# A two-layer transformer on eight cores: one product moved ahead of a gated unit, one halved around transposes, the first rows of x loaded in two parts

## The chip, the cores and the metric

The kernel runs as one program on the 8 cores of one Trainium2 chip. The metric is the device time of the slowest core, in microseconds (us). Before the change it is 299.88 us, the median of 3 runs (299.8 to 299.98).

## What is computed

Input x is 2 sequences of 1024 tokens with 128 features, all in float32. Each layer is x + attention(norm(x)) + ffn(norm(x)); the reference, cut to what matters here:

```python
def layer(x, attn, ffn):
    xn = (x - mean(x)) / sqrt(var(x) + 1e-5)
    return x + attn(xn) + ffn(xn)

# layer 0, attention: its own norm, q and k with rotation, gates and running sums, causal softmax
x2  = softmax(mask(q @ k.T)) @ v @ out_W + out_b + xn
att = x2 + gelu(norm(x2) @ mlp_W1 + mlp_b1) @ mlp_W2 + mlp_b2      # 128 -> 512 -> 128
# layer 0, ffn: ternary weights, 128 -> 512 -> 512 -> 512 -> 128
h   = silu((xn @ w1.T) * s1) * ((xn @ w2.T) * s2)
h   = gelu((h @ h1.T) * t1); h = gelu((h @ h2.T) * t2)
y   = (h @ w3.T) * w3_s
# layer 1: attention over 16 heads behind a convolution over tokens; ffn with its own
# attention over 16 heads, a router, and 8 experts (128 -> 512 -> 128), the best two gated
```

## The kernel before

**Tiling.** Four cores share a sequence. Each computes layer 0 for the whole sequence (1024 rows) and layer 1's queries for its own 256. The sequence is handled in two blocks of 512 rows (n or s = 0, 1), each of 4 tiles of 128 (BT = 4). Hidden sizes of 512 are 4 chunks of 128 (FC = 4, index k).

**Units.** The work on a block beside the attention is cut into units (kind, n, k): z (both input products of the ffn for chunk k, the silu on ScalarE, the product of both halves on VectorE: "the gated unit"), h1 and h2 (its hidden layers), y (its closing product), qk, gate, clock, p, v, turn (the attention's inputs), x2 (statistics and normalisation ahead of the attention layer's MLP), mt (transposes of those normalised rows), m1 and m2 (the MLP's two products). Each engine has a function unit(kind, n, k) with its own share. Block 0's y adds into x_tok (L476, L479). Block 0's m2 is 4 row tiles of 4 chunk products each; VectorE adds them into x_tok (L490) and goes on to the statistics and normalisation for layer 1.

**Order.** It is written out by hand in lists (L84 to L92). FIRST and EARLY run ahead of the first attention. BESIDE has a pair of lists for each round qt of that attention (rows qt*128 to qt*128+127). On TensorE a round is scores(qt + 1), the first list, turn_probs(qt) (transposes of the probabilities), the second list, weigh(qt) (product with v). TAIL follows the last round. VectorE and ScalarE run the same lists in the same order, each in a queue of its own, between their softmax steps. On ScalarE (L1496 ff.), in round 2, the first unit of BESIDE[2][0] that has a share there comes ahead of exps_0(3), the softmax row of the next round (L1482), which is followed by probs_turned(2) (L1489), the copy of turned probabilities. A change of function between silu, gelu and exp is a table load on ScalarE (L1344). On VectorE, in round 2, peak(3), keep(1) and invert(1) (a reciprocal of 128x512, L549) come ahead of BESIDE[2][0].

**Banks.** unit_banks() (L100) deals PSUM banks to the units by rotation in the order of the lists: banks 2 to 7 early, 5 to 7 from round 0 on. A unit waits until the last reader of its bank is done. z takes two banks, one freed by its silu (sil_done), one by VectorE's product (glu_done); y, mt, m1 and m2 take one. In the order before, z(1,1) has banks 7 and 5 (5 is free after z(1,0)'s silu), y(0,0) bank 6, z(1,2) banks 7 and 5 (free after z(1,1)'s silu and product), z(1,3) banks 6 and 7 (free after y's product with w3_s and after z(1,2)'s silu). In the tail mt(1,0) has bank 7, m2(0,0) bank 5, m1(1,1) bank 7 (free after mt's copy), m1(1,2) bank 5 (free after m2's addition).

**Start.** SP issues every load in one queue: x0 (rows of block 0, 256 KB), x1, the constants with the identity for transposes, weights. VectorE takes statistics of 4 tiles (L390, L393), ScalarE takes the root (L1351, function root), VectorE inverts and normalises (L414, L416). The same is done for block 1, then again on the normalised rows of both blocks (first_norm, L407, L398), as the attention has a norm of its own. TensorE runs WARM_UP = 15 products of zeros (L955), turns block 0's rows (turn_xn, L961), runs WARM_LATER = 5 more products of zeros (L966), then z(0,0) (L836), the transposes of block 1, z(0,1), z(0,2), the transposes for the attention, and EARLY from z(0,3) on. z(0,3) has the banks of z(0,0) and waits for its silu and product. ScalarE runs, in this order, root 1 (block 0), root 2 (block 1), xn_turned(0) (the copy of block 0's transposed rows, L1406), roots 3 and 4 on the normalised rows, the table load for silu, xn_turned(1), the silu of z(0,0) and z(0,1) (L1372), and so on.

Of the kernel before, what the change touches and what calls it, by code (L numbers as in the profile page):

```python
# [24 lines left out]
P = 128  # L25
D = 128
# [6 lines left out]
BT = 4  # L33
# [37 lines left out]
TABLES = dict(exp=6, gelu=10, silu=18, sqrt=3)  # L71

WARM_UP = 15
WARM_LATER = 5

# [2 lines left out]
def parts(kind, n, first=0, end=FC):  # L80
    return [(kind, n, k) for k in range(first, end)]
# [4 lines left out]
         + [("v", 0, 0), ("v", 1, 0)] + parts("h1", 0, 0, 2) + [("turn", 0, 0)] + parts("h1", 0, 2, 3) + [("qk", 1, 0)]  # L86
         + parts("h1", 0, 3) + parts("h2", 0, 0, 1))
BESIDE = ((parts("h2", 0, 1, 2), parts("h2", 0, 2, 3)), ([("turn", 1, 0)] + parts("h2", 0, 3, 4), parts("z", 1, 0, 1)),
          ([("z", 1, 1), ("y", 0, 0)], parts("z", 1, 2, 3)), ([], parts("h1", 1, 0, 3) + [("fold", 0, 0)]),
          ([("x2", 0, 0)] + parts("h1", 1, 3, 4), parts("h2", 1, 0, 1)), (parts("h2", 1, 1, 2), parts("h2", 1, 2, 3)),  # L90
          (parts("h2", 1, 3, 4), [("mt", 0, 0)] + parts("m1", 0, 0, 1)))
TAIL = (parts("m1", 0, 1) + [("x2", 1, 0), ("y", 1, 0)], [("mt", 1, 0), ("m2", 0, 0)] + parts("m1", 1), [("m2", 1, 0)])  # L92
EARLY_BANKS, LATER_BANKS = range(2, 8), range(5, 8)


# [4 lines left out]
def unit_banks():  # L100


    readers = {"qk": ("qk_scaled", "qk_scaled"), "gate": ("zg_kept",), "p": ("zp_kept",), "clock": ("zc_kept",),
               "v": ("v_kept",), "turn": ("q_kept", "k_kept"), "z": ("sil_done", "glu_done"), "h1": ("h1_done",),
               "h2": ("h2_done",), "y": ("y_done",), "x2": (), "mt": ("m_t_kept",), "m1": ("m1_done",),
               "m2": ("m2_kept",), "vw": ("vw_kept",), "fold": ("fold_kept",)}
    early = FIRST + EARLY
    later = [u for pair in BESIDE for units in pair for u in units] + [u for units in TAIL for u in units]
    later.insert(later.index(("z", 1, 2)) + 1, BEHIND)
    fixed = {("qk", 0, 0), ("qk", 1, 0), ("turn", 0, 0), ("y", 1, 0)}  # L110
    banks, read, at = {}, {0: ("n1_t_kept", 2), 1: ("n1_t_kept", 2)}, 0
    for u in early + later:
        kind, n, k = u
        count = FC * n + k + 1 if kind in ("z", "h1", "h2", "m1") else n + 1
        turn = (0, 1) if u in fixed else EARLY_BANKS if u in early else LATER_BANKS
        banks[u] = []
        for m, name in enumerate(readers[kind]):
            bank = turn[(m if u in fixed else at) % len(turn)]
            at += u not in fixed
            banks[u].append((bank, read.get(bank)))  # L120
            read[bank] = name, count
        if u == early[-1]:
            taken_over = {bank: read[bank] for bank in range(LATER_BANKS[0])}
    return banks, taken_over
# [27 lines left out]
def offsets(widths):  # L152
    at, n = {}, 0
    for name, w in widths:
# [10 lines left out]
ROWS = ["out_b", "mlp_b2", "w3_s", "bo", "l1g", "l1b", "l2g", "l2b"]  # L165
CST, CSTN = offsets((("ident", P), ("mask", P), ("sel_o", VW), ("sel_den", VW), ("rank", EXP), ("pick", CHUNKS), ("ones", 1)))
ROT, ROTN = offsets((("cos", KT * D), ("sin", KT * D)))
NDMA = dict(x0=1, x1=1, cst=1, rot=1, cols=1, rows=len(ROWS), w0=1, wfz_a=1, wfz_b=1, wfh1=1, wfh2=1, w1=1, sel_k=1, sel_q=1, we1=2, we2=2,
            be2=1)


# [29 lines left out]
def build(nc, t, out):  # L201
    ctx = ExitStack()
    with ctx:
# [180 lines left out]
        def _(dve):  # L384
# [34 lines left out]
            x_of = [lambda j, s=s: x_tok[:, tile(s * BT + j)] for s in range(2)]  # L419
            xn_of = [lambda j, s=s: xn_tok[:, tile(s * BT + j)] for s in range(2)]  # L420
            n1_of = [lambda j, s=s: stage1[:, s, tile(j)] for s in range(2)]
            for s in range(2):
                dve.wait_ge(landed[f"x{s}"], 16)
                stats(s, x_of[s], "var_ready")
                start_norm(s, s + 1)
            for s in range(2):
                dve.wait_ge(S["xn_ready"], BT * (s + 1))
# [396 lines left out]
        def _(pe):  # L824
# [58 lines left out]
            def unit(kind, n, k=0):  # L883
# [3 lines left out]
                        pe.wait_ge(S[last_read[0]], last_read[1])  # L887
                if kind == "x2":
                    return
                bank = BANKS[kind, n, k][0][0]  # L890
                xt = stage_t[:, n, :]
                if kind in ("qk", "gate", "p", "clock", "v"):
# [20 lines left out]
                elif kind in ("gate", "p", "clock"):  # L913
                    mm(ps[:, bank, :], w0[:, W0[kind]:W0[kind] + D], xt, start=True, stop=True).then_inc(
                        S[kind + "_psum"], 1)
                elif kind == "turn":
                    pe.wait_ge(S["rope_ready"], n + 1)
                    for m, (b, _) in enumerate(BANKS[kind, n, k]):
                        ins = turn(b, lambda j: qk1[:, n, tile(2 * j + m)])
                    ins.then_inc(S["rope_t_psum"], 1)  # L920
                elif kind == "z":
                    pe.wait_ge(landed["wfz_a"], 16)
                    if k >= FC // 2:
                        pe.wait_ge(landed["wfz_b"], 16)
                    pe.wait_ge(S["xn_t_kept"], n + 1)
                    z(n, k, [b for b, _ in BANKS[kind, n, k]])
                elif kind == "h1":
                    pe.wait_ge(landed["wfh1"], 16)
                    hidden("h1", hid0[n], k, bank, "h1_ready", "glu_done", FC * n)
                elif kind == "h2":  # L930
                    pe.wait_ge(landed["wfh2"], 16)
                    hidden("h2", h1, k, bank, "h2_ready", "h1_done", FC * n)
                elif kind == "y":
                    pe.wait_ge(S["h2_done"], FC * (n + 1))
                    last(bank, h2, w3, "y_ready", BT // 2 if n else 0)
                elif kind == "mt":
                    pe.wait_ge(S["m_n"], n + 1)
                    turn(bank, lambda j: stage1[:, n, tile(j)]).then_inc(S["m_t_psum"], 1)
                elif kind == "m1":
                    pe.wait_ge(S["m_t_kept"], n + 1)  # L940
                    at = W0["m1"] + k * P
                    mm(ps[:, bank, :], w0[:, at:at + P], stage_t[:, n, :], start=True, stop=True).then_inc(  # L942
                        S["m1_ready"], 1)
                elif kind == "m2":
                    if n:
                        pe.wait_ge(S["p_t_kept"], KT)
                        last_rows(bank, 3)
                    else:
                        pe.wait_ge(S["m1_done"], FC)
                        last(bank, mlp_h[0], w0[:, W0["m2"]:W0["m2"] + HID], "m2_ready")  # L950


            pe.wait_ge(S["consts"], 2)
# [382 lines left out]
        def _(act):  # L1336
# [59 lines left out]
                    unit(*u)  # L1396


            table("sqrt")
            act.wait_ge(S["consts"], 1)  # L1400
            for s in range(2):
                root(s, s + 1)

            def xn_turned(s):
                act.wait_ge(S["xn_t_psum"], s + 1)
                fn(xn_t[:, blk(s)], ps[:, s, :], ACT.Copy).then_inc(S["xn_t_kept"], 1)  # L1406

            xn_turned(0)
            for s in range(2):
                root(s, 2 + s + 1)  # L1410
            table("silu")
# [81 lines left out]
            for qt in range(KT - 2):  # L1493
# [1 line left out]
                    decay_exp(1)  # L1495
                    units(BESIDE[qt][0][:1])  # L1496
                if qt == 2:
                    units(BESIDE[qt][0][:1])
                exps_0(qt + 1)
                if qt not in (1, 2):  # L1500
                    units(BESIDE[qt][0])
# [248 lines left out]
        def _(sp):  # L1750
# [2 lines left out]

            xv = t["L0_attn_x"].rearrange("(n p) d -> p n d", p=P)
            xt3 = x_tok.rearrange("p (n d) -> p n d", d=D)
            for s in range(BLOCKS):
                load(f"x{s}", xt3[:, s * BT:(s + 1) * BT, :], xv[:, s * BT:(s + 1) * BT, :])
            load("cst", cst[:, :], t["consts"])

            def load_gates(name, first, end):  # L1760
# [181 lines left out]
```

## Time and profile before

| what | value |
|---|---|
| median of 3 runs | 299.88 us |
| profiled execution, its time | 299.73 us |
| its span, slowest core (core 7) | 297.9 us |
| spans of the 8 cores | 296.9 to 297.9 us |
| TensorE matmuls busy on core 7 | 280.4 us, 94% |
| VectorE, ScalarE, GpSimd busy | 64%, 64%, 19% |
| granted TensorE clock, mean by core | 0.995 to 1.000 |

The span runs from the first to the last instruction of a core. The profiled time is 1.8 us longer. In all rows below, times are us from the span's start, except those called ns. PE is TensorE, PEld its weight loads, DVE is VectorE, ACT is ScalarE, POOL is GpSimd, SPq is the queue of SP in which loads are issued. "[0.69 <-ACT big L1406]" behind a row says that the engine stood idle for 0.69 us ahead of it, and that the instruction of line 1406 on ScalarE ended that. "<-issue" is idle time for which the profile shows no releaser. x4 behind a row merges four instructions of one kind in a row. TensorE's products are pipelined, so that a group's recorded end overlaps with the next group's start by some 0.15 us when there is no wait between them.

### The profile page before, as it was taken

To read this page: it belongs to the slowest core of one execution; us is meant where nothing else is said; L and a number is where in the kernel's file an instruction comes from. 1 tells how busy PE (TensorE), PEld (TensorE's weight loads), DVE (VectorE), ACT (ScalarE), POOL (GpSimd) and SP (SyncE) were. 2 spreads that over 40 slices of the span, in tenths; PEclk is the share of its full clock that TensorE was granted. 3 is DMA by queue.
4 is the path that set the end of the run, shared out by engine and by line. 5 is a ranking of instruction groups with operands and counts; after the bars stand their busy time and mean duration, and the time that the engine had idled before them with its cause. 6 is when DMAs were issued, how large, how long until landed. Compare 5 with 4: busy or idle time off the path is not lost.

```text
span 297.9 us, 4703 instructions; the slowest of 8 cores (296.9 to 297.9 us)
## 1 busy us (share of the span) xinstructions
PE 280.4 (94%) x1720; PEld 159.4 (53%) x1720; DVE 192.0 (64%) x360; ACT 190.7 (64%) x353; POOL 57.7 (19%) x96
## 2 busy tenths in 40 slices
PE   8999999989999999999799899999999899989993
PEld 3455554537545556787455434343344444459993
DVE  2967994989705401336997798887889983514215
ACT  2379876676626447426486367777779699984442
POOL 0093060030003603116001847110110120000000
PEclk9999999999999999999999999999999999999999
DMA  5994201000000000000126661047100000000000
GB/s 135 308 316 51 103 0 53 0 0 2 0 0 21 34 0 0 3 0 0 31 78 116 118 211 51 9 81 221 17 0 4 3 0 3 0 0 2 0 3 18
DMA packets 13495, 14.85 MB, mean 50 GB/s; under 512 B 5400, under 2 KB 10016, under 8 KB 13088
## 3 DMA queue, kind: packets, MB, share of 16 engines
q1 hardware_dynamic: 13472, 14.55, 18.8%
q8 instruction: 14, 0.23, 0.3%
q14 instruction: 9, 0.07, 0.1%
HBM read 13.06 MB, written 1.44 MB: 49 GB/s over the span
## 4 chain that ended last, share of the span: by engine, by line
PE 66%; DVE 18%; ACT 9%; issue 3%; DMA 1%; POOL 1%; DVEq 0%; ACTq 0%; POOLq 0%
PE ps L845 12%; PE ps L1163 8%; PE ps L1185 6%; DVE neg_m L676 6%; ACT qk L1598 6%; PE ps L1198 6%; PE ps L1260 5%; PE ps L836 5%; PE ps L1318 4%; PE ps L850 4%; PE ps L1012 3%; PE ps L990 3%; PE ps L942 1%; PE ps L1002 1%; DMA big<-in_L_attn_x 1%
## 5 line engine op out<-in xcount | busy, mean ns | idle before, releaser
L1598 ACT ACTIVATE qk<-ps 128x512 f32<-128x512 f32 (+1 forms) x128 | 73.5, 600 | 21.5 <-PE ps L1185 20.7
L676 DVE TENSOR_REDUCE neg_m<-ps 128x1 f32<-128x1024 f32 x64 | 75.8, 1220 | 10.4 <-PE ps L1163 10.1
L845 PE MATMUL ps<-we,wf 128*128 128x512 f32 x128 | 57.1, 594 | 0.0
L845 PEld LDWEIGHTS ps<-we,wf 128*128 128x128 f32 x128 | 23.5, 190 | 25.3 <-issue 24.9
L1344 ACT ACT_TABLE_LOAD x23 | 29.5, 1283 | 1.1 <-PEq L1935 0.7
L1185 PE MATMUL ps<-qslot,kslot 128*128 128x256 bf16 x128 | 24.4, 275 | 0.4 <-DMA qslot<-m_t 0.4
L1185 PE MATMUL ps<-qk,kslot 128*128 128x256 bf16 x128 | 23.0, 275 | 0.4
L1185 PEld LDWEIGHTS ps<-qslot,kslot 128*128 128x128 bf16 x128 | 10.0, 97 | 20.6 <-ACT qk L1598 9.9
L1198 PE MATMUL ps<-qk,wf 128*32 128x256 f32 x256 | 20.5, 390 | 0.0
L1634 ACT ACTIVATE qk<-ps,cols 128x256 f32<-128x256 f32 x32 | 12.8, 474 | 11.8 <-PE ps L1260 11.7
L1163 PE MATMUL ps<-kslot,qk 128*128 128x512 bf16 x64 | 19.1, 380 | 1.2 <-DVE neg_m L676 1.1
L1163 PE MATMUL ps<-kslot,qslot 128*128 128x512 bf16 x64 | 18.9, 380 | 0.8 <-DVE neg_m L676 0.7
L836 PE MATMUL ps<-big,wf 128*128 128x512 f32 x32 | 15.3, 604 | 2.7 <-issue 2.0
L799 DVE SCALAR_TENSOR_TENSOR stage<-ps,gates,stage 128x128 f32<-128x128 f32 x14 | 4.3, 346 | 19.0 <-PE ps L1318 19.0
L1726 POOL CAST m_split<-neg_m 128x8 bf16<-128x8 f32 x8 | 1.5, 189 | 77.4 <-DVE neg_m L676 77.4
L1260 PE MATMUL ps<-stage_t,we 128*128 128x256 f32 x64 | 16.4, 389 | 0.0
L593 DVE TENSOR_REDUCE nm<-ps 128x1 f32<-128x128 f32 (+7 forms) x8 | 6.1, 758 | 15.8 <-PE ps L992 15.7
L1318 PEld LDWEIGHTS ps<-we,qk 128*128 128x128 f32 x128 | 15.3, 192 | 0.3
L1318 PE MATMUL ps<-we,qk 128*128 128x128 f32 x128 | 15.4, 275 | 0.0
L1185 PEld LDWEIGHTS ps<-qk,kslot 128*128 128x128 bf16 x128 | 9.7, 98 | 10.5 <-ACT qk L1598 5.1
L1260 PEld LDWEIGHTS ps<-stage_t,we 128*128 128x128 f32 x64 | 11.2, 190 | 2.0 <-issue 0.4
L1198 PE MATMUL ps<-qk,big 128*32 128x256 bf16 x128 | 9.4, 283 | 1.9 <-ACT qk L1598 0.7
(241 smaller groups left out, 446.7 us busy)
## 6 DMA issues: line engine op xcount, KB each, us to landing
we<-in_L_ffn_We SPq DMA_DIRECT2D x2, 1024.0 KB, 7.7
wf<-in_wf SPq DMA_DIRECT2D x1, 1280.0 KB, 16.8
rot<-in_rot SPq DMA_DIRECT2D x1, 1024.0 KB, 12.0
wf<-in_wf SPq DMA_DIRECT2D x1, 1024.0 KB, 14.8
w<-in_w SPq DMA_DIRECT2D x1, 960.0 KB, 9.6
kp_dram<-big SPq DMA_DIRECT2D x12, 64.0 KB
kslot<-kp_dram SPq DMA_DIRECT2D x2, 384.0 KB, 6.0
w<-in_w SPq DMA_DIRECT2D x1, 580.0 KB, 14.3
```

The costliest lines, as they stand in the source:

```text
L676: v.tensor_reduce(neg_m[:, g % 2, at:at + 1], pair, AX.X, ALU.max, negate=True).then_inc(S["ring_free"], 1)
L836: ins = mm(ps[:, b, :], wf[:, WF[w] + fc * P:WF[w] + (fc + 1) * P], xn_t[:, blk(n)], start=True, stop=True)
L845: ins = mm(ps[:, bank, :], wf[:, at:at + P], src[:, blk(fc)], start=fc == 0, stop=fc == FC - 1)
L850: ins = mm(ps[:, bank, tile(j)], src[:, fc * BLK + j * P:fc * BLK + (j + 1) * P], weights[:, fc * D:(fc + 1) * D], start=fc == 0, stop=fc ...
L1163: ins = mm(ps[:, bank + f, :], qslot[a][:, own_slot(h), tile(qt)], kslot[a][:, h // 2, blk(f)], start=True, stop=True)
L1185: ins = mm(ps[:, score_bank(n), pair * OWN:(pair + 1) * OWN], kslot[a][:, h // 2, tile(s)], qslot[a][:, own_slot(h), :], start=True, stop= ...
L1198: ins = mm(ps[VW * i:VW * (i + 1), 7, 0:OWN], va[a][:, s, GH * (g % GROUPS) + i, :], probs_of(a, step, (i % 2) * 2 * OWN + (i // 2) * OWN, ...
L1260: ins = mm(ps[:, 2 * (e % 2) + half, m * OWN:(m + 1) * OWN], we1[:, at:at + P], o1_t, start=True, stop=True)
L1318: ins = mm(ps[:, bank, tile(j)], qk[:, e % 2, fc * OWN + j * P:fc * OWN + (j + 1) * P], we2[:, at:at + D], start=fc == 0, stop=fc == FC - 1)
L1344: nc.scalar.add_instruction(mybir.InstLoadActFuncSet(name=nc.get_next_instruction_name(), act_func_set_id=TABLES[name], ins=[], outs=[]))
L1598: fn(probs_of(a, step, par * 2 * OWN, 2 * OWN), ps[:, score_bank(n), :], ACT.Exp, scale=HEAD_SCALE[a]).then_inc(S["probs_done"], 1)
L1634: fn(qk[:, e % 2, fc * OWN:(fc + 1) * OWN], ps[:, 2 * (e % 2) + fc // 2, (fc % 2) * OWN:(fc % 2 + 1) * OWN], ACT.Gelu, bias=col("be1", e * ...
```

## The change

In round 2, y(0,0) is put ahead of z(1,1). In the tail, m2(0,0) is split: its first two row tiles run ahead of mt(1,0), the other two ("m2b", with no bank of its own) behind it, ahead of m1(1,0). The rotation of banks follows the new order: y(0,0) has bank 7, z(1,1) banks 5 and 6, z(1,2) banks 7 (free after y's product with w3_s) and 5 (free after z(1,1)'s silu), z(1,3) banks 6 and 7 (free after z(1,1)'s product and z(1,2)'s silu); m2(0,0) has bank 7, mt(1,0) bank 5, m1(1,1) bank 7 (free after m2's addition), m1(1,2) bank 5. At the start, x0 is loaded in two halves of two tiles (x0a, x0b) by SP, x1 is issued by ScalarE ahead of its first table load, VectorE's statistics wait for each half, xn_turned(0) stands ahead of root 2 on ScalarE, and WARM_LATER is 2.

```diff
--- before.py
+++ after.py
@@ -71,7 +71,7 @@
 TABLES = dict(exp=6, gelu=10, silu=18, sqrt=3)
 
 WARM_UP = 15
-WARM_LATER = 5
+WARM_LATER = 2
 
 
 
@@ -86,10 +86,11 @@
          + [("v", 0, 0), ("v", 1, 0)] + parts("h1", 0, 0, 2) + [("turn", 0, 0)] + parts("h1", 0, 2, 3) + [("qk", 1, 0)]
          + parts("h1", 0, 3) + parts("h2", 0, 0, 1))
 BESIDE = ((parts("h2", 0, 1, 2), parts("h2", 0, 2, 3)), ([("turn", 1, 0)] + parts("h2", 0, 3, 4), parts("z", 1, 0, 1)),
-          ([("z", 1, 1), ("y", 0, 0)], parts("z", 1, 2, 3)), ([], parts("h1", 1, 0, 3) + [("fold", 0, 0)]),
+          ([("y", 0, 0), ("z", 1, 1)], parts("z", 1, 2, 3)), ([], parts("h1", 1, 0, 3) + [("fold", 0, 0)]),
           ([("x2", 0, 0)] + parts("h1", 1, 3, 4), parts("h2", 1, 0, 1)), (parts("h2", 1, 1, 2), parts("h2", 1, 2, 3)),
           (parts("h2", 1, 3, 4), [("mt", 0, 0)] + parts("m1", 0, 0, 1)))
-TAIL = (parts("m1", 0, 1) + [("x2", 1, 0), ("y", 1, 0)], [("mt", 1, 0), ("m2", 0, 0)] + parts("m1", 1), [("m2", 1, 0)])
+TAIL = (parts("m1", 0, 1) + [("x2", 1, 0), ("y", 1, 0)], [("m2", 0, 0), ("mt", 1, 0), ("m2b", 0, 0)] + parts("m1", 1),
+        [("m2", 1, 0)])
 EARLY_BANKS, LATER_BANKS = range(2, 8), range(5, 8)
 
 
@@ -103,7 +104,7 @@
     readers = {"qk": ("qk_scaled", "qk_scaled"), "gate": ("zg_kept",), "p": ("zp_kept",), "clock": ("zc_kept",),
                "v": ("v_kept",), "turn": ("q_kept", "k_kept"), "z": ("sil_done", "glu_done"), "h1": ("h1_done",),
                "h2": ("h2_done",), "y": ("y_done",), "x2": (), "mt": ("m_t_kept",), "m1": ("m1_done",),
-               "m2": ("m2_kept",), "vw": ("vw_kept",), "fold": ("fold_kept",)}
+               "m2": ("m2_kept",), "m2b": (), "vw": ("vw_kept",), "fold": ("fold_kept",)}
     early = FIRST + EARLY
     later = [u for pair in BESIDE for units in pair for u in units] + [u for units in TAIL for u in units]
     later.insert(later.index(("z", 1, 2)) + 1, BEHIND)
@@ -165,7 +166,7 @@
 ROWS = ["out_b", "mlp_b2", "w3_s", "bo", "l1g", "l1b", "l2g", "l2b"]
 CST, CSTN = offsets((("ident", P), ("mask", P), ("sel_o", VW), ("sel_den", VW), ("rank", EXP), ("pick", CHUNKS), ("ones", 1)))
 ROT, ROTN = offsets((("cos", KT * D), ("sin", KT * D)))
-NDMA = dict(x0=1, x1=1, cst=1, rot=1, cols=1, rows=len(ROWS), w0=1, wfz_a=1, wfz_b=1, wfh1=1, wfh2=1, w1=1, sel_k=1, sel_q=1, we1=2, we2=2,
+NDMA = dict(x0a=1, x0b=1, x1=1, cst=1, rot=1, cols=1, rows=len(ROWS), w0=1, wfz_a=1, wfz_b=1, wfh1=1, wfh2=1, w1=1, sel_k=1, sel_q=1, we1=2, we2=2,
             be2=1)
 
 
@@ -419,9 +420,23 @@
             x_of = [lambda j, s=s: x_tok[:, tile(s * BT + j)] for s in range(2)]
             xn_of = [lambda j, s=s: xn_tok[:, tile(s * BT + j)] for s in range(2)]
             n1_of = [lambda j, s=s: stage1[:, s, tile(j)] for s in range(2)]
+            def start_stats():
+
+                for j in range(BT):
+                    if j % 2 == 0:
+                        dve.wait_ge(landed[("x0a", "x0b")[j // 2]], 16)
+                    ins = v.bn_stats(st[:, 0, j, :], x_of[0](j))
+                link(ins)
+                for j in range(BT):
+                    ins = v.bn_aggr(mv[:, 0, j, :], st[:, 0, j, :])
+                ins.then_inc(S["var_ready"], 1)
+
             for s in range(2):
-                dve.wait_ge(landed[f"x{s}"], 16)
-                stats(s, x_of[s], "var_ready")
+                if s == 0:
+                    start_stats()
+                else:
+                    dve.wait_ge(landed["x1"], 16)
+                    stats(1, x_of[1], "var_ready")
                 start_norm(s, s + 1)
             for s in range(2):
                 dve.wait_ge(S["xn_ready"], BT * (s + 1))
@@ -886,6 +901,9 @@
                     if last_read:
                         pe.wait_ge(S[last_read[0]], last_read[1])
                 if kind == "x2":
+                    return
+                if kind == "m2b":
+                    last(BANKS["m2", 0, 0][0][0], mlp_h[0], w0[:, W0["m2"]:W0["m2"] + HID], "m2_ready", BT // 2)
                     return
                 bank = BANKS[kind, n, k][0][0]
                 xt = stage_t[:, n, :]
@@ -947,7 +965,7 @@
                         last_rows(bank, 3)
                     else:
                         pe.wait_ge(S["m1_done"], FC)
-                        last(bank, mlp_h[0], w0[:, W0["m2"]:W0["m2"] + HID], "m2_ready")
+                        last(bank, mlp_h[0], w0[:, W0["m2"]:W0["m2"] + HID], "m2_ready", 0, BT // 2)
 
 
             pe.wait_ge(S["consts"], 2)
@@ -1396,16 +1414,18 @@
                     unit(*u)
 
 
+            xv = t["L0_attn_x"].rearrange("(n p) d -> p n d", p=P)[:, BT:2 * BT, :]
+            nc.scalar.dma_start(x_tok[:, blk(1)].rearrange("p (n d) -> p n d", d=D), xv).then_inc(landed["x1"], 16)
             table("sqrt")
             act.wait_ge(S["consts"], 1)
-            for s in range(2):
-                root(s, s + 1)
 
             def xn_turned(s):
                 act.wait_ge(S["xn_t_psum"], s + 1)
                 fn(xn_t[:, blk(s)], ps[:, s, :], ACT.Copy).then_inc(S["xn_t_kept"], 1)
 
+            root(0, 1)
             xn_turned(0)
+            root(1, 2)
             for s in range(2):
                 root(s, 2 + s + 1)
             table("silu")
@@ -1495,7 +1515,7 @@
                     decay_exp(1)
                     units(BESIDE[qt][0][:1])
                 if qt == 2:
-                    units(BESIDE[qt][0][:1])
+                    units(BESIDE[qt][0])
                 exps_0(qt + 1)
                 if qt not in (1, 2):
                     units(BESIDE[qt][0])
@@ -1753,8 +1773,8 @@
 
             xv = t["L0_attn_x"].rearrange("(n p) d -> p n d", p=P)
             xt3 = x_tok.rearrange("p (n d) -> p n d", d=D)
-            for s in range(BLOCKS):
-                load(f"x{s}", xt3[:, s * BT:(s + 1) * BT, :], xv[:, s * BT:(s + 1) * BT, :])
+            for n in range(2):
+                load(f"x0{'ab'[n]}", xt3[:, 2 * n:2 * n + 2, :], xv[:, 2 * n:2 * n + 2, :])
             load("cst", cst[:, :], t["consts"])
 
             def load_gates(name, first, end):
```

## Rows read from the trace of the kernel before

**Rows 1.** Spans of all cores: us from first to last instruction, mean granted TensorE clock.

```profile
core 6: 296.9 us, clock 0.996
core 7: 297.9 us, clock 0.998
```

**Rows 2.** Timeline of ScalarE, first root, core 6 and then core 7: start, us, instruction.

```profile
5.08 0.30 ACT L1351 ACTIVATE sd<-mv,eps 128x4 f32<-128x4 f32 x1 [3.08 <-DVE mv L393]
...
6.17 0.30 ACT L1351 ACTIVATE sd<-mv,eps 128x4 f32<-128x4 f32 x1 [4.16 <-DVE mv L393]
```

**Rows 3.** Timeline of core 7, 0 to 17 us, all engines.

```profile
4.78 0.87 DVE L390 BATCH_NORM_STATS2 st<-big 128x6 f32<-128x128 f32 x4 [4.78 <-DMA big<-in_L_attn_x]
...
8.04 1.24 PE L966 MATMUL ps<-stage_t 128*128 128x512 bf16 x5
...
9.06 0.30 ACT L1351 ACTIVATE sd<-mv,eps 128x4 f32<-128x4 f32 x1 [2.59 <-DVE mv L393]
...
9.98 1.95 PE L836 MATMUL ps<-big,wf 128*128 128x512 f32 x4 [0.69 <-ACT big L1406]
...
13.11 0.30 ACT L1351 ACTIVATE sd<-mv,eps 128x4 f32<-128x4 f32 x1 [0.87 <-DVE mv L393]
...
16.01 1.41 DVE L471 SCALAR_TENSOR_TENSOR we<-ps,cols,stage 128x512 f32<-128x512 f32 x2 [0.48 <-ACT stage L1372]
...
16.83 0.30 PEld L836 LDWEIGHTS ps<-big,wf 128*128 128x128 f32 x2 [0.38 <-ACT stage L1372]
```

**Rows 4.** The loads of x: issue on core 7, landings on core 7 and core 5.

```profile
L1752 SPq DMA_DIRECT2D big<-in_L_attn_x x2: 439/464/490, 0.7 to 1.2; - x2
...
DMA to landing us min/median/max: 4.0/4.4/4.7
...
DMA to landing us min/median/max: 3.2/4.3/5.3
```

**Rows 5.** Timeline of TensorE, core 7, 61 to 78 us.

```profile
66.02 1.95 PE L836 MATMUL ps<-big,wf 128*128 128x512 f32 x4 [1.44 <-issue]
67.81 3.73 PE L850 MATMUL ps<-wf,we 128*128 128x128 f32 x32
...
72.11 1.95 PE L836 MATMUL ps<-big,wf 128*128 128x512 f32 x4 [0.24 <-issue]
...
74.89 1.96 PE L836 MATMUL ps<-big,wf 128*128 128x512 f32 x4 [0.16 <-issue]
```

**Rows 6.** Timeline of ScalarE, core 7, 68 to 75 us.

```profile
68.02 0.69 ACT L1372 ACTIVATE stage<-ps,cols 128x512 f32<-128x512 f32 x1 [2.09 <-PE ps L836]
...
70.02 0.69 ACT L1482 ACTIVATE qk<-ps,nm 128x512 f32<-128x512 f32 x1
...
71.91 0.49 ACT L1489 ACTIVATE rot<-ps 128x384 f32<-128x384 f32 x1 [1.12 <-PE ps L1002]
...
74.11 0.69 ACT L1372 ACTIVATE stage<-ps,cols 128x512 f32<-128x512 f32 x1 [0.40 <-PE ps L836]
```

**Rows 7.** Timeline of VectorE, core 7, 67 to 73 us.

```profile
67.88 3.35 DVE L549 RECIPROCAL big<-big 128x512 f32<-128x512 f32 x1
71.26 0.75 DVE L471 SCALAR_TENSOR_TENSOR we<-ps,cols,stage 128x512 f32<-128x512 f32 x1
71.93 0.68 DVE L476 TENSOR_TENSOR rot<-ps,rows 128x512 f32<-128x512 f32 x1
```

**Rows 8.** Timeline of TensorE, core 7, 129 to 137 us.

```profile
129.27 0.63 PE L829 MATMUL ps<-cst,stage 128*128 128x128 f32 x4 [0.64 <-DVE stage L398]
129.74 3.74 PE L850 MATMUL ps<-w,qk 128*128 128x128 f32 x32
133.31 3.60 PE L942 MATMUL ps<-stage_t,w 128*128 128x512 f32 x8
```

**Rows 9.** Timeline of VectorE, core 7, the addition of m2(0).

```profile
133.58 0.69 DVE L490 TENSOR_TENSOR big<-big,ps 128x512 f32<-128x512 f32 x1 [3.13 <-PE ps L850]
```

## The prediction

> **What bounds the kernel now.** I read the spans of all cores first, then the timeline of the slowest core (7) at the three places that the diff touches: the start, the fourth round of the first attention, the tail of the first layer. All times are microseconds.
>
> Core 6 ends 1.0 before core 7 [rows 1]. Their first root, which can't run before block 0's statistics are done, starts at 5.08 on core 6 and at 6.17 on core 7 [rows 2]: 1.09 apart. So what the first load of x gains or loses goes through to the end nearly in full, and the time is set by the core on which it lands last. At the start, core 7 waits for x until 4.78. From there a chain of VectorE and ScalarE runs on: the fourth root at 13.11 waits for VectorE's statistics, behind it stand a table load, a copy and the first gated unit's function, and VectorE's product starts at 16.01. TensorE's next gated unit, z(0,3) at 16.83, waits for that chain, its weight load for 0.38 [rows 3]. In the middle TensorE stands still for 1.44 before z(1,1) at 66.02 [rows 5]. In the tail it stands still for 0.64 at 129.27, for the normalised rows of block 1 [rows 8].
>
> **The start: two loads for block 0, x1 from ScalarE's queue, a copy ahead of a root, three warm-up products less.** The warm-up products take 1.24 / 5 = 0.25 each, so three fewer end 0.75 sooner. The copy ran behind the second root, and the gated unit at 9.98 had waited 0.69 for it [rows 3]. Both edits let that unit start up to 1.0 sooner, but I give them nothing: 16.83 is behind the VectorE/ScalarE chain through the root at 13.11, and neither edit moves that. What they free on TensorE becomes a wait for this chain. The opposite cost is nothing too: the second root waits until 9.06 for the statistics of x1. The copy moved ahead of it starts when the four transposes are done, which is just ahead of the warm-up products at 8.04 or a little behind their start, and takes 0.7 at most (a function of the same size takes 0.69 [rows 6]), so it ends by about 8.9.
>
> So only the landing counts. The SP queue issued x0 at 0.73 and x1 some 0.5 later, 256 KB each; they landed 4.0 and 4.7 after their issue, at 4.76 and 5.9 [rows 4]. So 256 KB took 1.15 and half of that takes 0.57. The SP queue still issues two loads ahead of the constants, so what follows is issued no later; ScalarE's issue, about 0.5, stands ahead of a table load with idle time behind it until 6.17 [rows 2]. Best case: x0a lands at 4.2, x0b where x0 did. Statistics of two tiles (0.87 / 2 = 0.44) are then done before x0b is there, and the chain gains 0.44. Worst case: x1 is now issued at 0.7 beside x0a, on a queue of its own, and x0b lands when x1 did. Core 7 ends these statistics at 5.9 + 0.44 = 6.34 in place of 4.78 + 0.87 = 5.65, a loss of 0.7; core 5, on which x1 landed at 1.2 + 5.3 = 6.5 [rows 4], at 6.95, which is 1.3 behind today's slowest. Between the two, with packets of x0a, x1 and x0b in turns, x0b would have 3/4 or so of the bytes ahead of it and cost about 0.3 in landing, against 0.44 won by the first half. I take 0 and keep -0.44 to +1.3.
>
> The Trainium skill, "DMA: Bandwidth & Descriptors", section "Queues, rings and completion order", speaks against this part: each DMA engine serves its queue rows in turns, by packets, and a load's completion signal lands only after every earlier write of that engine across its queues. By it the start would go toward the worst case. All loads before come from one queue, so no row here shows two queues together.
>
> **The middle: y(0,0) ahead of z(1,1).** z(1,1) waits for the bank that ScalarE frees with z(1,0)'s function. y needs neither that bank nor that function, so it starts at once behind the scores, at 66.02 - 1.44 = 64.58 less the 0.15 by which one group overlaps the next: 64.42. It takes 3.73 less that overlap, 3.57, and z(1,1) follows from 68.0, 1.95 long, to 69.9. This is not kept, because z(1,2) starts at 72.11 for VectorE's sake [rows 5]: VectorE inverts until 71.23, then makes z(1,1)'s product in 0.75 [rows 7], which frees z(1,2)'s bank. Worked through the rotation of banks 5 to 7, after the change z(1,2) waits for y's product in place of z(1,1)'s, 0.68, behind the same inversion. It starts at 72.04: 0.07 won of 1.44.
>
> ScalarE's queue has z(1,1)'s function ahead of the fourth softmax row, in the order of before. It ran at 68.02, now at 69.93; the softmax at 70.02 becomes 71.93; the copy of the probabilities (0.49 long), until now gated by TensorE at 71.91, becomes 71.93 + 0.69 = 72.62; a table load of 1.30 follows, and z(1,2)'s function starts at 74.42 in place of 74.11 [rows 6]. z(1,3) at 74.89 waits for exactly that function (its bank), so it comes at 75.20. Cost: **+0.3**. Behind it the scores, transposes and then three units of h1 (24 products) are queued, none of which waits for anything that isn't 0.3 late too, and nothing takes the 0.3 back. Bounds: -0.07 (ScalarE's chain hides) and +0.6 (each of its handovers, about 0.1, comes on top).
>
> **The tail: half of m2(0) ahead of block 1's transposes.** The idle 0.64 ends at 129.27; the products before it end at 128.63, and with the overlap of 0.15 the half starts at 128.48. m2 took 129.74 to 133.31, 3.57, thus 1.79 a half [rows 8]. Transposes at 130.27 (0.63 less overlap and restart, 0.44), second half 130.71 to 132.49: m1(1,0) begins at 132.49 in place of 133.31, 0.82 sooner. The rows of block 1 are normalised by 129.2, so the transposes wait for nothing, and ScalarE's copy of them is done by 131.8, inside the second half.
>
> A new wait: m2(0) has bank 7 now, which m1(1,1) takes over when VectorE has added it. That addition starts 0.10 behind m2's modelled end of 133.48 and takes 0.69 [rows 9]: now 132.75 to 133.44. A unit of m1 is two of the eight products of 3.60 [rows 8], 0.86 without the overlap: m1(1,1) would be due at 132.49 + 0.86 = 133.35, so it starts near 133.54, 0.19 late. m1(1,2), m1(1,3), their functions on ScalarE and m2(1) are queued behind it and come 0.19 late as well; block 0's own normalisation on VectorE and GpSimd keeps the whole 0.8. Sum: **-0.6**. Bounds: -0.8 (the wait costs nothing) and -0.3 (the bank's handover and a restart of TensorE's queue cost 0.5).
>
> **Sum:** 0 + 0.3 - 0.6 = -0.3. The profiled run was 299.73, its span 297.9 and 1.8 around it, 0.15 under the median of 299.88. I put the difference on the median: **299.6**.
>
> **The rivals.**
> *B, the loads land well.* x0b lands where x0 did and the start gives -0.44; with the middle at 0 to +0.3 the sum is -0.75 to -1.1: 298.8 to 299.1. For it: core 7's x0 and x1 followed each other by 1.15 in one queue, so bytes in order are possible; ScalarE's load could begin later than SP's. Against it: x1 is issued at the same moment as x0a.
> *C, slower.* The first load of x on two queues at once: x1's 256 KB, wanted only after block 0 is normalised, compete with x0b, which everything waits for. Price: 0.7 on core 7, 1.3 by core 5's landing, so the sum is +0.4 to +1.0: 300.3 to 300.9. It decides the sign when x0b lands more than 0.3 behind the 4.76 of before; the change is over 0.2% slower once it lands 0.9 behind. For it: nothing but x0 and x1 is issued before the constants, so they share whatever the first microseconds give.
> *D, no change in the tail.* VectorE's addition, 0.69, hands bank 7 over so late that the 0.82 is given back; sum +0.3 or less, 300.0. Against it: the order in rows 8 and 9 leaves 0.1 to 0.2 of overlap missing, not 0.8.
> The big prize, 1.44 in the middle (total near 298.5), needs VectorE's inversion to end earlier than 71.2, and nothing in the change moves it.
>
> **How the numbers follow.** A measurement tells 0.2% (0.6) from no change here. The forecast, with the start within some 0.3 of level, has 0.42, of which 0.35 is within 0.2%, 0.05 faster, 0.02 slower. B has 0.30, all faster. C has 0.25, of which 0.06 stays within 0.2%. D has 0.03, within. Together: faster 0.35, same 0.44, slower 0.21. The range of 298.7 to 300.8 takes in all of B with the best tail and C but for its last tenth. The likeliest case alone gives 299.2 to 300.0.
>
> **What would show it.** Start: block 0's first statistics at 4.2 to 4.8, the last two of them no later than 5.2; the fourth root at 13.1 and the product behind it at 16.0, though the first gated unit starts near 9. A fourth root at 13.8 or later is C; at 12.7, B. Middle: no wait at 64.5, a wait of about 1.5 ahead of z(1,2) at 72.0 (on the scale of before), z(1,3) 0.3 late. If z(1,2) comes before 71.9, my reading of VectorE's inversion is wrong. Tail: no wait for block 1's rows; a wait of 0.1 to 0.3 before m1(1,1), for VectorE's addition; the first attention layer's end 0.6 sooner against its start. From there to the end the distance stays what it was.

## The result: slower by 0.6 us, and the profile after

The changed kernel takes 300.46 us, the median of 19 runs, against 299.86 us for the kernel before in as many: ratio 1.002, 95% interval 1.0014 to 1.0027. I had forecast 0.3 us less; the measured time lies in my rival C (300.3 to 300.9). Three of the runs below (start_alone, tail_alone, after_x1_on_sp) came from a chip on which cores 4 to 7 had a granted clock of 0.97, with the kernel before too, so they are compared by cores 0 to 3.

Spans of the changed kernel, from the view of all cores:

```profile
core 5: 298.8 us, clock 0.996
core 6: 297.4 us, clock 0.997
core 7: 298.5 us, clock 0.997
```

The slowest core is core 5, 0.9 behind the slowest of before [rows 1]. Its timeline at the start, all engines:

```profile
0.72 0.48 ACTq L1418 DMA_DIRECT2D big<-in_L_attn_x  x1
...
3.79 0.49 DVE L428 BATCH_NORM_STATS2 st<-big 128x6 f32<-128x128 f32 x2 [3.79 <-DMA big<-in_L_attn_x]
6.17 0.49 DVE L428 BATCH_NORM_STATS2 st<-big 128x6 f32<-128x128 f32 x2 [1.89 <-DMA big<-in_L_attn_x]
...
7.17 0.30 ACT L1369 ACTIVATE sd<-mv,eps 128x4 f32<-128x4 f32 x1 [4.65 <-DVE mv L431]
...
14.11 0.30 ACT L1369 ACTIVATE sd<-mv,eps 128x4 f32<-128x4 f32 x1 [0.87 <-DVE mv L394]
...
17.86 1.53 PE L851 MATMUL ps<-big,wf 128*128 128x512 f32 x3 [0.62 <-ACT stage L1390]
```

and the landings of the three loads of x on that core:

```profile
DMA to landing us min/median/max: 3.0/4.0/4.9
```

x0a landed first, at 3.7. VectorE took its two statistics and then stood idle for 1.89, for x0b. That landed at 6.15, 4.9 after its issue at 1.2. x1, issued by ScalarE at 0.72 and not needed yet, has the 4.0 of the three and was there at 4.7: it overtook the half on which everything waits. The first root starts at 7.17 where it was 6.17 [rows 2], the fourth at 14.11 where it was 13.11 [rows 3], z(0,3) at 17.86 where it was 16.86. So 1.0 is lost at the start, on the slowest core. Over all eight cores x0b landed at 4.75 to 6.17, and on each of them x1 was there 0.2 to 1.5 before it. On cores 0, 1 and 7 even x0a, half of the bytes, came only at 4.7 to 5.1.

z(0,3) before, TensorE on core 7:

```profile
16.86 1.53 PE L836 MATMUL ps<-big,wf 128*128 128x512 f32 x3 [0.18 <-issue]
```

The middle, TensorE on core 5:

```profile
65.47 3.79 PE L865 MATMUL ps<-wf,we 128*128 128x128 f32 x32
69.10 1.88 PE L851 MATMUL ps<-big,wf 128*128 128x512 f32 x4
...
73.06 1.98 PE L851 MATMUL ps<-big,wf 128*128 128x512 f32 x4 [1.75 <-DVE rot L491]
...
76.28 1.95 PE L851 MATMUL ps<-big,wf 128*128 128x512 f32 x4 [0.56 <-issue]
...
79.65 0.59 PE L860 MATMUL ps<-we,wf 128*128 128x512 f32 x1
```

and ScalarE:

```profile
71.02 0.69 ACT L1390 ACTIVATE stage<-ps,cols 128x512 f32<-128x512 f32 x1 [4.04 <-PE ps L851]
71.73 1.28 ACT L1362 ACT_TABLE_LOAD   x1
73.02 0.69 ACT L1502 ACTIVATE qk<-ps,nm 128x512 f32<-128x512 f32 x1
...
73.70 0.48 ACT L1509 ACTIVATE rot<-ps 128x384 f32<-128x384 f32 x1
74.20 1.28 ACT L1362 ACT_TABLE_LOAD   x1
75.49 0.69 ACT L1390 ACTIVATE stage<-ps,cols 128x512 f32<-128x512 f32 x1
```

The wait of 1.44 ahead of z(1,1) is gone [rows 5]. In its place z(1,2) waits 1.75, for line 491, VectorE's product of y behind its inversion. Distances from z(0,3) compare the stage without the start. For z(1,2): 73.06 - 17.86 = 55.20, before 72.11 - 16.86 = 55.25, so nothing of the 1.44 is kept. For z(1,3): 58.42, before 58.03, so 0.39 is lost. ScalarE shows why: softmax, copy and table load follow z(1,1)'s function without a gap, and z(1,2)'s function comes behind them, 0.4 after z(1,2) itself is ready.

The tail, TensorE on core 5:

```profile
129.86 1.95 PE L865 MATMUL ps<-w,qk 128*128 128x128 f32 x16
131.65 0.60 PE L844 MATMUL ps<-cst,stage 128*128 128x128 f32 x4
132.08 1.95 PE L865 MATMUL ps<-w,qk 128*128 128x128 f32 x16
133.87 3.85 PE L960 MATMUL ps<-stage_t,w 128*128 128x512 f32 x8
...
139.59 0.60 PE L1061 MATMUL ps<-cst,stage 128*128 128x128 f32 x4
```

The wait for block 1's normalised rows is gone [rows 8]. The eight products of m1 last 3.85 in place of 3.60: that is the new wait, 0.25, for the addition of m2(0). From the first product of h1(1,0) to layer 1's first transposes it is 139.59 - 79.65 = 59.94; before it was 60.52 (78.26 to 138.78). The tail gained 0.58. The two rows of before, TensorE on core 7:

```profile
78.26 2.31 PE L845 MATMUL ps<-we,wf 128*128 128x512 f32 x5
...
138.78 0.60 PE L1043 MATMUL ps<-cst,stage 128*128 128x128 f32 x4
```

So the slowest core's books are +1.0 (start), +0.4 (middle), -0.6 (tail): +0.8, of a measured 0.9 of span.

### The profile page after: what moved, and what is told of

It is laid out like the page before. It is cut to its first block, busy times and chain, and to the rows that moved or that the text cites. A ratio compares the mean times of both kernels' runs of the same rounds, so it can differ in the third digit from the quotient of the medians.

```text
span 298.8 us, 4698 instructions; the slowest of 8 cores (297.4 to 298.8 us)
## 1 busy us (share of the span) xinstructions
PE 279.7 (94%) x1717; PEld 159.0 (53%) x1717; DVE 192.2 (64%) x360; ACT 190.7 (64%) x353; POOL 57.7 (19%) x96
## 3 DMA queue, kind: packets, MB, share of 16 engines
HBM read 13.06 MB, written 1.44 MB: 49 GB/s over the span
## 4 chain that ended last, share of the span: by engine, by line
PE 62%; DVE 20%; ACT 11%; issue 3%; DMA 2%; POOL 0%; SPq 0%; ACTq 0%; DVEq 0%; POOLq 0%
PE ps L860 12%; PE ps L1181 8%; PE ps L1203 6%; DVE neg_m L691 6%; ACT qk L1618 6%; PE ps L1216 6%; PE ps L1278 5%; PE ps L1336 4%; PE ps L865 4%; PE ps L1030 3%; PE ps L1008 2%; PE ps L960 2%; ACT L1362 2%; PE ps L851 2%; DMA big<-in_L_attn_x 2%
```

## The experiments

Every kernel is the kernel before with the named edit, unless said otherwise.

**The middle alone.**

```diff
-          ([("z", 1, 1), ("y", 0, 0)], parts("z", 1, 2, 3)), ...
+          ([("y", 0, 0), ("z", 1, 1)], parts("z", 1, 2, 3)), ...
                 if qt == 2:
-                    units(BESIDE[qt][0][:1])
+                    units(BESIDE[qt][0])
```

The swap in the list can't stand without the second edit: ScalarE took only the first unit of the list in this round, which is now y, with no share on ScalarE, so z(1,1)'s function would never run and TensorE would wait for its bank for ever.

> The kernel before with y(0,0) ahead of z(1,1) alone. Theory (VectorE's inversion holds z(1,2), ScalarE's queue makes z(1,3) 0.3 to 0.4 late behind it): no wait ahead of y, a wait of 1.5 or more ahead of z(1,2), and the stretch from z(0,3) to the first product of h1(1,0) 61.7 to 61.8 against 61.4; time +0.3 to +0.4 us. Rival (the 1.44 us are saved when the start isn't disturbed): -1.0 us or more.

Measured: 300.12 against 299.78 us, ratio 1.0012 (1.0004 to 1.0021), so +0.34. The stretch from z(0,3) to h1(1,0) is 61.78 on core 7 (15.77 to 77.55), before 61.40. TensorE there:

```profile
70.96 1.98 PE L836 MATMUL ps<-big,wf 128*128 128x512 f32 x4 [1.75 <-DVE rot L476]
...
74.18 1.95 PE L836 MATMUL ps<-big,wf 128*128 128x512 f32 x4 [0.57 <-issue]
```

The loss is there without the start's edits: the theory holds, and the rival is out.

**The middle with ScalarE's order changed.**

```diff
                 if qt == 2:
-                    units(BESIDE[qt][0][:1])
                 exps_0(qt + 1)
-                if qt not in (1, 2):
+                if qt != 1:
                     units(BESIDE[qt][0])
```

> The same, and on ScalarE z(1,1)'s function behind the fourth softmax row instead of ahead of it. Theory: ScalarE's softmax then runs before z(1,1) is ready, only a table load and the function stand between z(1,1) and z(1,2)'s function, so z(1,3) is no longer late; but z(1,2) still waits for VectorE's inversion until 72: the stretch is 61.3 to 61.5, time within 0.1 us of before. Rival (ScalarE's order was all that held the 1.44 back): -1.0 us.

Measured: 299.90 against 299.78 us, ratio 1.0004 (0.9995 to 1.0012). z(1,3) no longer is late and z(1,2) still waits 1.75; the stretch on core 7 is 61.40. So the loss of 0.39 is ScalarE's order, and that order isn't what keeps the 1.44 from being gained.

```profile
71.93 1.98 PE L836 MATMUL ps<-big,wf 128*128 128x512 f32 x4 [1.75 <-DVE rot L476]
...
74.74 1.96 PE L836 MATMUL ps<-big,wf 128*128 128x512 f32 x4 [0.16 <-issue]
```

**The middle without block 1's inversion**, and a control. Both kernels leave out invert(1), so block 1's gates are not inverted. The first has the order of the experiment above (y first, z(1,1)'s function behind the softmax row), the second the order of before on both engines.

```diff
-                if qt == 2:
-                    invert(1)
```

> y(0,0) ahead of z(1,1), ScalarE's function of z(1,1) behind the softmax row, and block 1's inversion (the reciprocal of 128x512 on VectorE) left out, so that block 1's gates are not inverted. To be read beside the kernel before with the same inversion left out. Theory (the inversion holds the 1.44): z(1,2) starts as soon as z(1,1)'s function is done, near 70.8 on core 7's scale of before, and the stretch from z(0,3) to h1(1,0) is some 60.0. Rival (something else holds it): 61 or more.

> The kernel before with block 1's inversion left out and the order of units as before: the control for the run without inversion. Theory: the wait of 1.44 ahead of z(1,1) stays, z(1,2) follows the transposes at once, and the stretch from z(0,3) to h1(1,0) is 60.9 to 61.1 (61.4 with the inversion), 1.0 longer than in the changed order. Rival: as long as in the changed order, within 0.2.

One execution each. Core 0, TensorE, the changed order:

```profile
70.06 1.95 PE L834 MATMUL ps<-big,wf 128*128 128x512 f32 x4 [0.50 <-issue]
...
76.20 1.02 PE L843 MATMUL ps<-we,wf 128*128 128x512 f32 x2
```

and the order of before:

```profile
65.45 1.96 PE L834 MATMUL ps<-big,wf 128*128 128x512 f32 x4 [1.44 <-issue]
```

The stretches from z(0,3) are 60.05 (16.15 to 76.20) and 61.03 (16.27 to 77.30), as expected, and within 0.04 of that on every other core. With the inversion out of the way the new order is worth 0.98; with it, nothing (61.40 in both orders). So VectorE's inversion holds back 0.98 of the 1.44. The remaining 0.50 is the wait of z(1,2) at 70.06 in the row above: z(1,1)'s function ends at 69.96 there, and frees one of its banks.

**The tail alone**, on two chips.

```diff
-TAIL = (..., [("mt", 1, 0), ("m2", 0, 0)] + parts("m1", 1), [("m2", 1, 0)])
+TAIL = (..., [("m2", 0, 0), ("mt", 1, 0), ("m2b", 0, 0)] + parts("m1", 1), [("m2", 1, 0)])
```

(with the function "m2b" as in the change)

> The kernel before with the halved m2(0) alone. Theory: the stretch from the first product of h1(1,0) to the transposes of layer 1's block 0 is 59.9 against 60.5, time -0.6 us. Rival (VectorE's addition hands bank 7 over too late, or layer 1 waits for something else and takes the gain back): 0 to -0.2 us.

> The halved m2(0) alone, a second time, on another chip than the first. Theory: the stretch from h1(1,0) to the transposes of layer 1 is 59.9 against 60.5 and the time 0.5 to 0.6 us under before. Rival (the shorter tail is taken back later in the program): within 0.2 us of before.

First chip, the slowest of cores 0 to 3: 297.45 against 297.8 (medians of 8 and 11 executions), -0.35, less than expected. Second chip: 299.17 against 299.82 us, ratio 0.9974 (0.9963 to 0.9986), so -0.65. The stretch is 59.94 on core 3 (78.44 to 138.38). ScalarE in that run shows the new wait: m1(1,1)'s function waits 0.43 for its product, the two behind it 0.17, the ordinary distance, as all of them did before.

```profile
134.83 0.69 ACT L1395 ACTIVATE qk<-ps,cols 128x512 f32<-128x512 f32 x1 [0.43 <-PE ps L945]
135.69 0.69 ACT L1395 ACTIVATE qk<-ps,cols 128x512 f32<-128x512 f32 x1 [0.17 <-PE ps L945]
```

**The start alone**: all of the start's edits of the change, nothing else.

> The kernel before with the start's edits alone (two loads for block 0, x1 issued by ScalarE, copy ahead of root 2, three warm-up products less); middle and tail as before. Theory (the start carries the whole loss, since x0b lands beside x1): slowest core's first root about 7.0 against 6.2 before, time +0.8 to +1.0 us. Rival (middle and tail together cost, the start is level): within 0.3 us of before.

The slowest of cores 0 to 3: 298.7 against 297.8, +0.9 (medians of 8 and 11 executions). The slowest first root came at 6.94. The theory holds, and the rival is out. Middle and tail measured +0.34 and -0.65 by themselves, and 0.9 + 0.34 - 0.65 = +0.6 is the whole change.

**The copy ahead of root 2, and two warm-up products.**

```diff
-            for s in range(2):
-                root(s, s + 1)
+            root(0, 1)
             xn_turned(0)
+            root(1, 2)
-WARM_LATER = 5
+WARM_LATER = 2
```

> The kernel before with block 0's copy ahead of root 2 and two later warm-up products in place of five, alone. Theory (the chain over VectorE and ScalarE sets z(0,3)): the first gated unit starts 0.8 to 1.0 sooner, z(0,3) where it was; time within 0.1 us of before. Rival (TensorE's own row of work sets it, as the chain of waits has it): -0.5 us or more.

Measured: 299.94 against 299.78 us, ratio 1.0007 (0.9998 to 1.0015). On core 7, TensorE:

```profile
9.54 1.98 PE L836 MATMUL ps<-big,wf 128*128 128x512 f32 x4 [0.70 <-DMA wf<-in_wf]
...
17.06 1.96 PE L836 MATMUL ps<-big,wf 128*128 128x512 f32 x4 [0.62 <-ACT stage L1372]
```

x landed at 4.98 here. From the fourth root (13.31) to z(0,3) it is 3.75, and so it was before (13.11 to 16.86): no gain, and the time that TensorE wins ahead of z(0,3) comes back as a wait of 0.62. Two details that I had missed: z(0,0) now waits 0.70 for its weights, and on cores 1 and 6, where x landed first, root 2 came 3.35 and 3.14 behind root 1 in place of 2.89, since the copy stands ahead of it. Those cores have time to spare.

**x1 on ScalarE's queue alone**, x0 in one load.

```diff
-            for s in range(BLOCKS):
-                load(f"x{s}", xt3[:, s * BT:(s + 1) * BT, :], xv[:, s * BT:(s + 1) * BT, :])
+            load("x0", xt3[:, 0:BT, :], xv[:, 0:BT, :])
...
+            nc.scalar.dma_start(x_tok[:, blk(1)].rearrange("p (n d) -> p n d", d=D), xv).then_inc(landed["x1"], 16)
```

> The kernel before with x1 issued by ScalarE alone; x0 stays one load. Theory (x1 beside x0 delays x0): first root at 6.5 to 7.0 on the slowest core in place of 6.2, time +0.5 to +0.9 us. Rival (it is the half issued 0.5 later, not the second queue, that lands late): x0 lands as before, 0 to +0.2 us.

Measured: 301.98 against 299.78 us, ratio 1.0081 (1.0062 to 1.0101): +2.2, over twice what I expected. x0 landed at 4.1 to 6.75 on the eight cores. Core 3, VectorE, and the landings of its two loads:

```profile
6.75 0.87 DVE L390 BATCH_NORM_STATS2 st<-big 128x6 f32<-128x128 f32 x4 [6.75 <-DMA big<-in_L_attn_x]
```

```profile
DMA to landing us min/median/max: 6.0/6.8/7.7
```

Issued at the same moment, both landed late on this core, at 6.75 and 8.4, and so they did on cores 0, 5 and 6 (x0 at 6.2 to 6.5, x1 at 7.9 to 8.6). One behind the other they had landed at 4.76 and 5.9 on the slowest core of before [rows 4]. On cores 1, 2 and 4 neither was late: x0 at 4.1 to 4.6, x1 at 4.4 to 4.9. The harm is uneven, and the slowest core sets the time.

Not all of the 2.2 can be put on the second queue. With x1 gone from SP's queue, the loads behind it are issued 0.5 sooner as well, the constants at 1.23 in place of 1.76:

```profile
1.23 0.49 SPq L1754 DMA_DIRECT2D cst<-in_consts  x1
```

In the changed kernel SP issues two loads ahead of the constants, as before, so it doesn't have this part. Whether the split made the second queue less bad there is not shown.

**The changed kernel with x1 back on SP**, behind x0b.

```diff
-            nc.scalar.dma_start(x_tok[:, blk(1)].rearrange("p (n d) -> p n d", d=D), xv).then_inc(landed["x1"], 16)
...
             for n in range(2):
                 load(f"x0{'ab'[n]}", xt3[:, 2 * n:2 * n + 2, :], xv[:, 2 * n:2 * n + 2, :])
+            load("x1", xt3[:, BT:2 * BT, :], xv[:, BT:2 * BT, :])
```

> The changed kernel, with x1 issued by SP behind x0b and ahead of the constants, as before, in place of by ScalarE. Theory (two queues at once make x0b late): the first root comes at 5.7 to 6.2 on the slowest core against 7.2, time 0.9 to 1.4 us under the changed kernel's, thus -0.3 to -0.8 against before. Rival (the split itself makes x0b late, whichever queue has x1): no better than the changed kernel, +0.4 to +0.6 us.

The slowest of cores 0 to 3: 299.1 against 297.8 (medians of 11 executions each). This expectation failed: the time is 1.3 over before, not under it. Only its first half came near: x0a landed at 2.9 to 3.3, x0b at 3.7 to 5.4, the first root at 4.7 to 6.4, where 5.7 to 6.2 was expected on the slowest core and the changed kernel had 7.17. Core 3 shows where it went, VectorE first:

```profile
3.17 0.49 DVE L428 BATCH_NORM_STATS2 st<-big 128x6 f32<-128x128 f32 x2 [3.17 <-DMA big<-in_L_attn_x]
3.91 0.49 DVE L428 BATCH_NORM_STATS2 st<-big 128x6 f32<-128x128 f32 x2 [0.25 <-DMA big<-in_L_attn_x]
...
8.00 0.87 DVE L391 BATCH_NORM_STATS2 st<-big 128x6 f32<-128x128 f32 x4 [1.43 <-DMA big<-in_L_attn_x]
8.90 0.38 DVE L394 BATCH_NORM_AGGREGATE mv<-st 128x2 f32<-128x6 f32 x4
```

then TensorE's transposes of block 0:

```profile
9.05 0.65 PE L979 MATMUL ps<-cst,big 128*128 128x128 f32 x4 [2.02 <-DMA cst<-in_consts]
```

and ScalarE:

```profile
9.74 0.60 ACT L1422 ACTIVATE big<-ps 128x512 f32<-128x512 f32 x1 [4.54 <-PE ps L979]
10.24 0.29 ACT L1369 ACTIVATE sd<-mv,eps 128x4 f32<-128x4 f32 x1
```

x1, third in the queue, came 1.43 after VectorE was free for it. The constants, fourth, came at 9.05, and with them the transposes and the copy. The copy stands ahead of root 2, so root 2 waited until 10.24 although x1's statistics were done at 9.28. Here the copy's place cost 0.96, on top of the 1.43 that VectorE had waited for x1. No run has this kernel with the copy behind root 2, so the split of its 1.3 between the two is read from this trace and not shown by a change.

**x1 on ScalarE's queue once x0a has landed**, with the tail.

```diff
+            act.wait_ge(landed["x0a"], 16)
+            nc.scalar.dma_start(x_tok[:, blk(1)].rearrange("p (n d) -> p n d", d=D), xv).then_inc(landed["x1"], 16)
             table("sqrt")
```

> The halved m2(0), x0a and x0b by SP, and x1 by ScalarE only when x0a has landed. Theory (x1's bytes beside x0b make it late): x0b lands at 3.6 to 4.9, the first root 0.3 or so sooner than in the kernel before; x1 is then issued at about 3.2 and lands by 7.5 to 8, which is late for root 2 on some cores, so the fourth root is where it was or up to 0.5 late: time 0 to 0.8 us under before. Rival (splitting makes x0b late): first root 6.3 or later on the slowest core.

Measured: 317.21 against 299.82 us. x0b landed at 4.3 to 5.0, near the 3.6 to 4.9 of the theory, and the slowest first root came at 6.03, but x1 didn't land at 7.5. Core 0, VectorE, and that core's stretches (us, then busy time and count of PE, PEld, DVE, ACT, POOL, granted clock, DMA share, GB/s):

```profile
22.41 0.87 DVE L390 BATCH_NORM_STATS2 st<-big 128x6 f32<-128x128 f32 x4 [14.94 <-DMA big<-in_L_attn_x]
```

```profile
12.00:16.00 4.00, 0.00 (x0) 0.00 (x0) 0.00 (x0) 0.00 (x0) 0.00 (x0) 0.66 1.00 317
16.00:24.00 8.00, 0.00 (x0) 0.00 (x0) 1.25 (x8) 0.27 (x2) 0.00 (x0) 0.50 0.79 256
24.00:40.00 16.00, 15.34 (x44) 8.54 (x45) 10.51 (x38) 9.16 (x28) 7.49 (x6) 0.80 0.30 67
```

x1 was issued at 3.59, beside weights of megabytes in SP's queue, and took 18.8 to land; the DMA engines were busy for 79% or more of each stretch until then. Core 2 had 18.5, the other six 8.1 to 9.4. TensorE did nothing from 9 to 24, and its granted clock fell to 0.50, the lower of its two levels, until it had worked again for a while. The expected price was wrong by far: 17 over before, where 0 to 0.8 under was expected.

**x0's halves on the two queues**, x1 behind x0a on SP, with the tail.

```diff
-            for s in range(BLOCKS):
-                load(f"x{s}", xt3[:, s * BT:(s + 1) * BT, :], xv[:, s * BT:(s + 1) * BT, :])
+            load("x0a", xt3[:, 0:2, :], xv[:, 0:2, :])
+            load("x1", xt3[:, BT:2 * BT, :], xv[:, BT:2 * BT, :])
...
+            nc.scalar.dma_start(x_tok[:, 2 * P:4 * P].rearrange("p (n d) -> p n d", d=D), xv).then_inc(landed["x0b"], 16)
```

> The halved m2(0), and x0a issued by SP and x0b by ScalarE at the same moment, x1 by SP behind x0a. Theory (what counts is how many bytes are in flight beside x0): both halves land within 0.3 of each other, where x0 landed whole (3.6 to 4.8), since no other load is in flight for the first half microsecond; 0.5 to 0.8 us under before. Rival (a load on ScalarE's queue lands late by itself): x0b at 5 or later, over before.

Measured: 298.93 against 299.82 us, ratio 0.9969 (0.9958 to 0.998), the best of the kernels here that leave nothing out. Block 0's statistics started at 3.4 to 4.4. A load on ScalarE's queue is not late by itself: x0b landed 2.9 to 3.9 after its issue. Against the tail alone on the same chip (299.17) the 0.24 is less than the intervals can tell apart.

**The start's loads side by side.** The first root needs all of block 0, so it shows when x0, or both halves, had landed. One profiled execution each, us:

| loads of x | first root, mean of 8 cores | slowest core |
|---|---|---|
| x0, x1 on SP: eight kernels with this start or with only the copy moved | 5.34 to 5.91 | 5.92 to 6.46 |
| x0a, x0b, x1 on SP | 5.71 | 6.41 |
| x0a, x0b on SP, x1 on ScalarE after x0a landed | 5.72 | 6.03 |
| x0a, x0b on SP, x1 on ScalarE at once (start_alone; changed kernel) | 6.15; 6.64 | 6.94; 7.17 |
| x0 on SP, x1 on ScalarE at once | 6.91 | 8.13 |
| x0a on SP, x0b on ScalarE, x1 on SP | 5.19 | 5.78 |

Splitting by itself leaves the first root where it was. It is late in the three kernels that issue x1 on the second queue at the start, and in no other.

## Why the prediction was wrong

*Start, "I take 0".* This step failed. The start cost 1.0 on the slowest core, and 0.9 with the start's edits alone. The values it lay between were right: the worst case, x0b landing when x1 did, gave a loss of 0.7 on core 7 and 1.3 by core 5's landing. The choice between them was not: I let x0b share with the other loads at a price of 0.3 and paid it with 0.44 for the first half. That 0.3 doesn't follow from the prediction's own rows. If x0b has 3/4 of the 512 KB ahead of it, that is 128 KB more than x0 had, 0.57 at 1.15 for 256 KB. And with equal turns x1 has moved all of its 256 KB by the time that x0a and x0b are through, which is the worst case and no middle. The statistics are complete only with x0b, so an early x0a buys at most its own 0.44, and x0b landed up to 1.4 later than the latest x0 (6.17 against 4.78). The Trainium skill's rule in "DMA: Bandwidth & Descriptors", section "Queues, rings and completion order", which I had called a warning toward the worst case, was the better guide. By that rule, engines serving their queue rows in turns, x1 shares from the first byte. The landings of x1 (4.7) and x0b (6.15) on core 5 agree so far, and so do the first roots of the table above; no run shows the turns themselves. C deserved more weight than the forecast.

*Start, the copy and the warm-up at nothing.* Right for this kernel: the kernel with these edits alone is within the measurement of before, with 3.75 from the fourth root to z(0,3) in both. "The opposite cost is nothing" holds only where the constants come early: the copy waits for transposes, these for the constants, and root 2 stands behind. With the constants fourth in the queue this cost 0.96.

*Middle, +0.3.* Right in mechanism and nearly in size: +0.39 in the profile, +0.34 in time. The inversion holds z(1,2), shown by taking it out (60.05 against 61.03); ScalarE's order makes z(1,3) late, shown by changing it. The prize that the prediction put behind the inversion, 1.44, is 0.98 without it.

*Tail, -0.6.* Right: -0.58 in the profile, -0.65 by itself. The new wait, forecast at 0.19, was 0.25.

*Spans carry the start through.* Right: first roots 1.0 apart, spans 0.9 apart.

*Rivals.* C came true, with 1.0 at the start. B's condition, x0b landing where x0 did, was not met in the changed kernel (4.75 to 6.17 against 3.70 to 4.78). D is out: the tail gave 0.58.

What stays open: why two simultaneous loads of 256 KB, in two queues, both end later on some cores (6.75 and 8.4) than the same loads one behind the other (4.76 and 5.9) and on others don't, how much of that is the constants' earlier issue, and why x1's share beside large weight loads is so small. Packets of unequal size by turns are a guess; no run here shows their order.

## What to carry to other kernels

At a kernel's start, keep a load that isn't needed yet behind the one on which everything waits, in the same queue. Issued at the same moment on another queue, it can make the needed one late and land ahead of it, as x1 did (4.7 against 6.15). A wait that ends early is worth only what the next queue lets through; before moving work on one engine, look up on the others what the follower waits for (here an inversion on VectorE, which swallowed 0.98 of 1.44). Splitting a load helps only if the last part lands later by less than the work that the first part lets go ahead, here 0.44.

## What was unexpected of the hardware

A load of 256 KB issued 2.2 to 2.9 us later than the first ones, on a second queue, landed 8.1 us after its issue on one core and 18.8 on another, with 193 to 322 GB/s moved meanwhile. In one queue a load of the same size came later for one more load ahead of it, though the bytes ahead were the same: x1 (256 KB) landed 3.9 to 5.3 us after its issue as the second load and 4.5 to 6.4 as the third, the constants (166 KB) 4.9 to 6.3 as the third and 4.7 to 6.9 as the fourth. With TensorE idle from 9 to 24 us, the granted clock was 0.66 in the stretch from 12 to 16 and 0.50 from 16 to 24.
